# First attention regrouped: quarter steps of turns, scores, value products, in a kernel of two attention and two expert layers

**Profiler page.** How to read it: one execution, slowest core, us unless ns; L and a number is a source line. 1 busy time by engine, 2 the same in 40 slices (tenths; PEclk the granted TensorE clock), 3 DMA queues, 4 the chain that set the end, 5 groups by cost and what they waited for, 6 DMA issues and landing times. The chain is left out here.

```text
span 3658.0 us, 85065 instructions
## 1 busy us (share of the span) xinstructions
PE 3051.3 (83%) x29797; PEld 1640.3 (45%) x29798; DVE 2289.5 (63%) x4549; ACT 2078.5 (57%) x2939; POOL 1507.4 (41%) x901
## 2 busy tenths in 40 slices
PE   7945999999999999999999999972695299997374
PEld 4622555555555555555555555542473023332253
DVE  5754766676676676676676667752465487873343
ACT  4534766676676676676676667740473156665111
POOL 4523555555555565555555555524203300100113
PEclk9976999999999999999999999985797589998587
DMA  6955212221221221221221222123112433321312
GB/s 210 312 178 112 57 42 65 69 55 46 72 52 40 72 55 44 65 59 39 67 57 42 64 69 51 41 67 115 49 52 74 119 68 65 64 56 32 95 49 66
DMA packets 269460, 274.80 MB, mean 75 GB/s; under 512 B 51224, under 2 KB 233016, under 8 KB 269112
## 3 DMA queue, kind: packets, MB, share of 16 engines
q1 hardware_dynamic: 255632, 240.65, 25.5%
q10 hardware_dynamic: 7360, 16.81, 1.5%
q0 software_dynamic: 6144, 12.60, 1.2%
HBM read 187.02 MB, written 82.34 MB: 74 GB/s over the span
## 5 line engine op out<-in xcount | busy, mean ns | idle before, releaser
L1079 POOL TENSOR_TENSOR attention_prob<-attention_prob,attention_side 128x1024 f32<-128x1024 f32 x512 | 1149.4, 2245 | 950.8 <-ACT attention_prob L1165 950.8
L1224 DVE CUSTOM_DVE_ANT_0 attention_prob<-attention_s_ps,attention_away 128x1601 f32<-128x1601 f32 x512 | 935.0, 1826 | 320.2 <-PE attention_s_ps L1101 296.2
L1120 PE MATMUL attention_t_ps<-ident,attention_prob 128*128 128x128 f32 (+1 forms) x6656 | 1113.6, 292 | 0.2 <-ACT attention_turned_sb L1176 0.2
L1176 ACT COPY attention_turned_sb<-attention_t_ps 128x512 f32<-128x512 f32 x1024 | 601.2, 587 | 618.5 <-PE attention_t_ps L1120 618.5
L1120 PEld LDWEIGHTS attention_t_ps<-ident,attention_prob 128*128 128x128 f32 (+1 forms) x6656 | 727.8, 144 | 359.1 <-issue 354.0
L1165 ACT ACTIVATE attention_prob<-attention_prob,attention_lowest 128x1601 f32<-128x1601 f32 x512 | 837.1, 1635 | 24.8 <-DVE attention_lowest L1224 24.8
L1139 PE MATMUL attention_o_ps<-attention_turned_sb,attention_values 128*8 128x128 f32 x13312 | 679.5, 277 | 3.6 <-DVE attention_turned_sb L1238 3.6
L1238 DVE TENSOR_TENSOR attention_turned_sb<-attention_t_ps,attention_side_t 128x512 f32<-128x512 f32 (+1 forms) x640 | 441.9, 690 | 282.4 <-PE attention_t_ps L1120 264.5
L1101 PE MATMUL attention_s_ps<-attention_keys,attention_queries 48*128 48x512 bf16 (+1 forms) x2048 | 462.2, 347 | 86.4 <-issue 42.8
L837 DVE CUSTOM_DVE_ANT_0 attention1late_waste<-attention1late_a_ps,attention1late_away 128x449 bf16<-128x449 f32 x512 | 298.3, 625 | 57.6 <-PE attention1late_a_ps L709 54.2
L800 ACT ACTIVATE attention1late_prob<-attention1late_b_ps 128x1024 f32<-128x1024 f32 (+1 forms) x256 | 261.8, 1023 | 115.8 <-PE attention1late_b_ps L740 109.1
(11 more groups left out here) (212 smaller groups left out, 2713.6 us busy)
## 6 DMA issues: line engine op xcount, KB each, us to landing
attention_mask<-in_mask SPq DMA_DIRECT2D x32, 800.5 KB, 5.0
k_stack<-context_part SPq DMA_DIRECT2D x48, 400.2 KB, 6.5
attention_keys<-k_stack SPq DMA_DIRECT2D x128, 150.1 KB
attention_side<-in_side SPq DMA_DIRECT2D x32, 512.0 KB, 6.2
v_rows<-context_v_stage SPq DMA_DIRECT2D x16, 832.0 KB, 5.8
attention_values<-v_rows SPq DMA_DIRECT2D x64, 208.0 KB, 2.5
attention_keys<-k_stack SPq DMA_DIRECT2D x128, 100.1 KB
context_ctx_t<-in_ctx_t ACTq DMA_DIRECT2D x14, 800.5 KB, 7.9
```

The lines of the kernel that those rows point to most:

```text
L1079: nc.gpsimd.tensor_tensor(prob[:, slot, 0:GT * P], prob[:, slot, 0:GT * P], side[:, qt], ALU.mult).then_inc(weighted, 1)
L1120: last = nc.tensor.transpose(t_ps[0:m, (s * KT + pos) % NBANK, j * P:(j + 1) * P], prob[:, (s * HG + j) % NSLOT, kt * P:kt * P + m], ident[:])
L1176: nc.scalar.copy(turned_sb[0:m, (s * KT + pos) % NPT], t_ps[0:m, (s * KT + pos) % NBANK]).then_inc(out_by_act, 1)
L1224: nc.vector.tensor_tensor_reduce(prob[:, (s * HG + j) % NSLOT], scores(u), away[:, qt], 1.0, 3e38, ALU.add, ALU.min, lowest[:, u:u + 1]).t ...
```

**Starting point.**

| what | value |
|---|---|
| median of 3 runs | 3653.4 us (3652.9 to 3657.08) |
| the profiled execution's own time | 3659.76 us |
| its span | 3658.0 us |
| busy: PE, DVE, ACT, POOL | 83%, 63%, 57%, 41% of the span |
| granted PE clock, mean | 0.894 of full speed |
| first attention, first to last step's end | 360.7 to 2440.8 us |
| 1400 to 1512 us: PE, DVE, ACT, POOL busy | 111.29, 81.45, 82.16, 66.00 of 112 us, clock 1.00 |
| 1520 to 1532 us (from one batch entry to the next) | PE busy 6.96 of 12 us, clock 0.64 |

**Task.**

```python
logits = jnp.einsum('bhqd,bhkd->bhqk', q, k) / jnp.sqrt(jnp.asarray(dh, q.dtype))
neg = (1.0 - mask.astype(q.dtype)) * -1000000000.0
logits = logits + neg[:, None, :, :]
attn = jax.nn.softmax(logits, axis=-1)
attn = attn * group_prob[:, None, :, :]
out = jnp.einsum('bhqk,bhkd->bhqd', attn, v)
out = out.transpose(0, 2, 1, 3).reshape(query.shape[0], -1, H * dh)
return out @ wo_k + wo_b
```

**Patch.** The first attention gets a function of its own. The loop over batch entries is written out. A step has four quarters with 3, 3, 3 and 4 chunks, and every engine walks the quarters by one list. PE turns a quarter's chunks one after the other, makes the scores of one unit (8 ahead), then multiplies the values of the quarter before. ACT copies its chunks out and then does the unit's exponential; DVE copies its chunks out and then does the unit's mask and minimum. The keys lie in two halves of 801 on two groups of partitions, so that a unit's scores are two pairs of products. Turned chunks and the step's end share a ring of three PSUM banks (`TRING`); the mask is prepared by POOL, and the step's output is fetched by DVE.

```diff
+    HALF = -(-S2 // 2)
+    WIDE = 2 * HALF
+    CUTS = ((0, BANK), (BANK, HALF))
+    ORDER = (0, 1, 8, 2, 3, 9, 4, 5, 10, 6, 7, 11, 12)
+    GROUP = ((0, 3), (3, 6), (6, 9), (9, KT))
...
+    AHEAD = 8
+    NSLOT = 12
+    NPT = 8
+    TRING = 3
...
+    def by_act(kt):
+        return kt < GT
...
+    def walk(unit=None, turn=None, value=None, collect=None, turn_o=None, rows=None, project=None, unit_late=False, unit_mid=False):
+        for n in range(AHEAD):
+            if unit:
+                unit(n)
+        for q in range(4 * TSTEPS + 4):
+            step, j = divmod(q, 4)
+            if unit and not unit_late and not unit_mid and q + AHEAD < TUNITS:
+                unit(q + AHEAD)
+            if turn and step < TSTEPS:
+                for pos in range(*GROUP[j]):
+                    turn(step * KT + pos)
+            if step and j == 1 and turn_o:
+                turn_o(step - 1)
+            if step and j == 2 and step % NG == 0 and rows:
+                rows(step // NG - 1)
+            if step and j == 3 and step % NG == 0 and project:
+                project(step // NG - 1)
+            if unit and unit_mid and q + AHEAD < TUNITS:
+                unit(q + AHEAD)
+            if value and 0 < q <= 4 * TSTEPS:
+                was, i = divmod(q - 1, 4)
+                for pos in range(*GROUP[i]):
+                    value(was * KT + pos)
+            if unit and unit_late and q + AHEAD < TUNITS:
+                unit(q + AHEAD)
+            if step and j == 0 and collect:
+                collect(step - 1)
+
+    banks = []
+    walk(turn=lambda n: banks.append(("chunk", n)), turn_o=lambda n: banks.append(("o", n)),
+         rows=lambda n: banks.append(("rows", n)), project=lambda n: banks.append(("project", n)))
+    bank_number = {what: n for n, what in enumerate(banks)}
...
+            @block.tensor
...
+                def free_bank(kind, i):
+                    n = bank_number[kind, i]
+                    if n >= TRING:
+                        was, at = banks[n - TRING]
+                        if was == "chunk" and by_act(chunk_at(at)[2]):
+                            pe.wait_ge(out_by_act, outs(at))
...
+                    return n % TRING
...
+                def unit(n):
...
+                    if n:
+                        pe.wait_ge(masked, n)
+                    for n0, n1 in CUTS:
+                        for half in range(2):
+                            rows = slice(half * 64, half * 64 + ROWS)
+                            last = nc.tensor.matmul(s_ps[:, half, n0:n1], queries[rows, qt, h, :], keys[rows, h, n0:n1], start=True, stop=True)
+                    last.then_inc(scored, 1)
+                def turn(n):
...
+                    bank, m = free_bank("chunk", n), key_width(kt)
+                    for j in range(HG):
+                        last = nc.tensor.transpose(t_ps[0:m, bank, j * P:(j + 1) * P], prob[:, (step * HG + j) % NSLOT, kt * P:kt * P + m], ident[:])
+                    last.then_inc(turned, 1)
...
+                def turn_o(step):
+                    pe.wait_ge(o_out, step + 1)
+                    bank = free_bank("o", step)
+                    nc.tensor.transpose(t_ps[:, bank, 0:P], o_sb[:], ident[:]).then_inc(o_turned, 1)
...
+                walk(unit, turn, value, None, turn_o, rows, project, unit_mid=True)
+            @block.scalar
+            def _(act):
+                def unit(n):
+                    act.wait_ge(masked, n + 1)
...
+                def turn(n):
+                    step, pos, kt = chunk_at(n)
+                    if not by_act(kt):
+                        return
+                    act.wait_ge(turned, n + 1)
...
+                walk(unit, turn, None, None, None, rows, None, unit_late=True)
+            @block.vector
...
+                    dve.wait_ge(scored, n + 1)
+                    dve.nop(nofuse=True)
+                    nc.vector.tensor_tensor_reduce(prob[:, n % NSLOT].rearrange("p (a k) -> p a k", a=2), s_ps[:, :, 0:HALF],
+                                                   away[:, qt].rearrange("p (a k) -> p a k", a=2), 1.0, 3e38,
+                                                   ALU.add, ALU.min, lowest[:, u:u + 1]).then_inc(masked, 1)
...
+                walk(unit, turn, None, collect, turn_o, None, project, unit_late=True)
...
 def attention_phase(nc, kept, w, layer, k_stack, v_rows, q_stack, x_rows, x_new_rows,
                     first=0, late=None):
...
+    if layer == 0:
+        return weighed_attention(nc, kept, w, k_stack, v_rows, q_stack, x_rows, x_new_rows)
```

More of the change, by code:

```diff
@@ L860, in _, with weighed_attention, key_width, where @@
                     walk(unit, None, None, None, turn, None, project)
+def weighed_attention(nc, kept, w, k_stack, v_rows, q_stack, x_rows, x_new_rows):
+    ident, gates = kept["ident"], kept["gates"]
+    GT = 8
+    HALF = -(-S2 // 2)
[3 more added lines that the diff above has]
+    GROUP = ((0, 3), (3, 6), (6, 9), (9, KT))
+    NA, NV = GT, KT - GT
+    TSTEPS = B * STEPS
+    TUNITS = B * UNITS
+    AHEAD = 8
+    NSLOT = 12
+    NPT = 8
+    TRING = 3
+    FAR = 1e30
+    def key_width(kt):
+        return P if kt < KT - 1 else TAIL
+    def where(step):
+        b, s = divmod(step, STEPS)
+        return b, s // NG, s % NG
+    def chunk_at(n):
+        step, pos = divmod(n, KT)
+        return step, pos, ORDER[pos]
+    def by_act(kt):
+        return kt < GT
+    def outs(n):
+        step, pos, kt = chunk_at(n)
+        return step * (NA if by_act(kt) else NV) + sum(by_act(k) == by_act(kt) for k in ORDER[:pos]) + 1
+    def walk(unit=None, turn=None, value=None, collect=None, turn_o=None, rows=None, project=None, unit_late=False, unit_mid=False):
[29 more added lines that the diff above has]
+    bank_number = {what: n for n, what in enumerate(banks)}
+    def bank_of(kind, i):
+        return bank_number[kind, i] % TRING
+    with ExitStack() as ctx:
+        c = Chip(nc, ctx, "attention0")
+        keys, queries = c.sb("keys", [P, H, HALF + 1], BF16), c.sb("queries", [P, QT, H, P], BF16)
+        values = c.sb("values", [P, NG, KT, 32])
+        mask, away = c.sb("mask", [P, S2], I32), c.sb("away", [P, QT, WIDE])
+        side, side_t = c.sb("side", [P, QT, GT * P]), c.sb("side_t", [P, QT, KT - GT, P])
+        prob = c.sb("prob", [P, NSLOT, WIDE])
+        lowest, total, inverse = c.sb("lowest", [P, UNITS]), c.sb("total", [P, UNITS]), c.sb("inverse", [P, UNITS])
+        turned_sb = c.sb("turned_sb", [P, NPT, BANK])
+        o_sb, o_rows, o_t = c.sb("o_sb", [P, P]), c.sb("o_rows", [P, P]), c.sb("o_t", [P, P])
+        wo, bo = c.sb("wo", [P, P]), c.sb("bo", [P, P])
+        x_old, x_new = c.sb("x_old", [P, QT, P]), c.sb("x_new", [P, QT, P])
+        s_ps, t_ps, o_ps = c.ps("s_ps", [P, 2, 2 * BANK]), c.ps("t_ps", [P, TRING, BANK]), c.ps("o_ps", [P, BANK])
+        weights_in, bias_made, o_cleared, pads_made = (c.sem(n) for n in ("weights_in", "bias_made", "o_cleared", "pads_made"))
+        keys_in = [c.sem(f"keys_in{g}") for g in range(NG)]
+        values_in = [c.sem(f"values_in{g}") for g in range(NG)]
+        queries_in, side_in, side_t_in, x_in, x_stored = (
+            [c.sem(f"{n}{q}") for q in range(QT)] for n in ("queries_in", "side_in", "side_t_in", "x_in", "x_stored"))
+        mask_in, away_made, x_ready = c.sem("mask_in"), c.sem("away_made"), c.sem("x_ready")
+        scored, masked, exped, weighted = (c.sem(n) for n in ("scored", "masked", "exped", "weighted"))
+        turned, out_by_act, out_by_dve, valued = (c.sem(n) for n in ("turned", "out_by_act", "out_by_dve", "valued"))
+        o_out, o_turned, inverse_made, o_normed = (c.sem(n) for n in ("o_out", "o_turned", "inverse_made", "o_normed"))
+        rows_turned, rows_out, projected, finished = (c.sem(n) for n in ("rows_turned", "rows_out", "projected", "finished"))
+        with nc.Block() as block:
+            @block.sync
+            def _(sp):
+                sp.dma_start(wo[:], w["wo0"]).then_inc(weights_in, 16)
+                sp.dma_start(bo[:], w["bo0"].partition_broadcast(P)).then_inc(weights_in, 16)
+                def load_mask(i):
+                    b, qt = divmod(i, QT)
+                    if i:
+                        sp.wait_ge(away_made, i)
+                    sp.dma_start(mask[:], w["mask0"][b, qt * P:(qt + 1) * P]).then_inc(mask_in, 16)
+                def load_queries(b, qt):
+                    if b:
+                        sp.wait_ge(scored, (b - 1) * UNITS + (qt + 1) * NG * HG)
+                    at = b * S + qt * P
+                    for half in range(2):
+                        sp.dma_start(queries[half * 64:half * 64 + ROWS, qt],
+                                     q_stack[0, :, :, at:at + P].rearrange("h r q -> r h q")).then_inc(queries_in[qt], 16)
+                def load_keys(b, g):
+                    if b:
+                        sp.wait_ge(scored, (b - 1) * UNITS + (NG + g + 1) * HG)
+                    h = g * HG
```

(246 more changed lines are left out.)

**Effect.** The edit cost 2.3% of the run time.

The changed kernel takes 3741.2 us (median of 4 runs, 3730.8 to 3746.06) beside 3654.4 us before (median of 4 runs): a ratio of 1.0233, 95% interval 1.0209 to 1.0257. It is slower, by 87 us, where 3905 us had been forecast, with a range of 3810 to 4020. The profiled execution took 3730.8 us, with a span of 3729.0 us.

A forecast was written before the change was run, and what follows sets the result against it. The prediction took one chain through ACT, PE and DVE to bound the first attention: 17.4 us a step, plus 0.3 and 0.7, gives 18.4 against 16.4; over 127 steps 255 us more, so 3905 us, range 3810 to 4020.

The forecast's parts named there:

- one chain: Second and fourth quarters: nothing overlaps from exponential to exponential, PE's scores standing behind a blocked transpose; 5.5 and 5.8 us.
- The shape: Quarters of a step: second 5.5 us, fourth 5.8, first and third 3.0 each; every fourth step adds about 2.9.
- exponential to ACT's first copy: Second and fourth quarters: ACT reaches the copy only after the exponential of the quarter before, 1.73 us.
- first copy to PE's turn or transpose: Second and fourth quarters: ACT's copy that frees the bank, 0.59 us, then 0.23 to PE.
- turn to scores: Fourth quarter: PE's turn of the fourth chunk, 0.65 us, ahead of the scores.
- step-end transpose to scores: Second quarter: one transpose of 0.33 us in place of the turn, making the quarter 5.5 us.
- scores to minimum: Second and fourth quarters: 1.00 us, about 0.6 by estimate if the two halves of the scores run side by side.
- DVE's own copy, fourth quarter, added: DVE's copy before the minimum adds about 0.3 us to a step of 17.4 us.
- minimum to exponential: Second and fourth quarters: from DVE's minimum to ACT's exponential, 2.04 us.
- two copies by ACT: First and third quarters: bound by ACT, two copies and an exponential, 3.0 us each.
- a way upward: If PE's clock falls in its longer waits, the time goes further up; no size given.
- The way to the other side: Copies get ahead of the exponential; engines need some 12 to 13 us a step; with 13.8, near 3320 us.

**Why the kernel became slower, and why by 87 us and not by 250.**

**The main cause.** The prediction said that the three banks for turned chunks tie the engines into one chain: in the second and fourth quarter of a step PE needs a bank a second time, ACT empties it only after its exponential, and PE's next scores, DVE's minimum and the next exponential all stand behind that. This is what happens. With the chunks reordered so that DVE and not ACT empties those banks, and nothing else altered, the kernel took 3384.2 us in place of 3741.2, faster than the 3654.4 us before the change. With PE's scores ahead of its turns and DVE's minimum ahead of its copies, so that neither stands behind a late bank, it took 3101.1 us. With the chain opened in this way the same change gains 553 us on the kernel before: the gaps between batch entries are gone, and PE has less work (it was shown busy for 3051 us of the profiled execution before and for 2655 in the changed kernel). With the chain closed, a step takes 0.7 us more than before in three of four and 1.9 us more in the fourth, about 130 us in all, and quarters that run longer than their kind add 62 us; about 110 us of gaps came off. That makes some 80 us, and the steps of the two profiled executions differ by 77 us (2156.7 and 2080.1).

**The shape was right.** Of the four quarters of a step two were forecast long, 5.5 and 5.8 us, and two short, 3.0 us each, with 2.9 us more in every fourth step; measured were 5.11, 5.40, 2.74 and 2.72, with 2.7 us more.

**The step that failed: the terms of the chain were too long.** The sum was 18.4 us a step; 17.0 were measured. The first attention had taken 16.4 us a step before, so the error of 1.4 us is more than half of the forecast difference of 2.0. Term by term, forecast and then measured from start to start in one step:

| term | forecast, us | measured, us |
|---|---|---|
| exponential to ACT's first copy | 1.73 | 1.63 to 1.64 |
| first copy to PE's turn or transpose | 0.82 | 0.61 to 0.71 |
| turn to scores | 0.65 | 0.59 |
| step-end transpose to scores | 0.33 | 0.23 |
| scores to minimum | 0.6 | 0.67 |
| DVE's own copy, fourth quarter, added | 0.3 | 0.04 |
| minimum to exponential | 2.04 | 1.86 to 1.87 |
| two copies by ACT | about 1.2 | 1.05 |

Only the estimate from scores to minimum was short. In a step the exponentials were long by 0.4 us in all, the two pairs of copies that bound the short quarters by about 0.3, minimum to exponential twice by 0.17, the two ways from ACT's copy to PE by 0.3 together and DVE's own copy by 0.26. Most of this has one reason: durations were added where the next start was wanted. In these rows an instruction's end often lies behind the start of the next one on its engine. ACT's two copies last 0.575 us each in the mean and fill 1.05 us, an overlap of 0.10. The Trainium skill, in "ScalarE: Activation LUTs", section "What ACT_TABLE_LOAD costs", gives about 93 ns by which back-to-back ACTIVATEs overlap; the trace agrees. Two terms were long for other reasons. The 2.04 us from minimum to exponential came from a place where ACT was busy with another copy (of the step's output, the last row here, from the kernel before); one unit earlier the same distance is 1.88 us, and the changed kernel has 1.86 to 1.87:

```profile
1501.42 1.82 DVE L1224 CUSTOM_DVE_ANT_0 attention_prob<-attention_s_ps,attention_away 128x1601 f32<-128x1601 f32 x1 [0.46 <-PE attention_s_ps L1101]
...
1503.30 1.63 ACT L1165 ACTIVATE attention_prob<-attention_prob,attention_lowest 128x1601 f32<-128x1601 f32 x1
...
1507.77 0.27 ACT L1181 COPY attention_o_sb<-attention_o_ps 128x128 f32<-128x128 f32 x1
```

DVE's own copy runs beside the scores (from 1493.41 to 1494.10 in the trace of the changed kernel) and so delays the minimum by 0.04 us and not by 0.3. The gain from scores in two halves was nearly as estimated: PE goes on 0.45 us after their start, beside 0.78 before, and the minimum starts after 0.67 us, forecast at 0.6.

**What was left out hid part of the error.** The sum had no term for PE's clock, which the prediction named only as a way upward. In the profiled execution of the changed kernel, the busy times of PE, PEld, DVE, ACT and POOL by stretches of 5 us, with the granted clock in the third column from the end:

```profile
1505.00:1510.00 5.00, 2.98 (x41) 2.10 (x41) 2.53 (x3) 2.83 (x6) 2.00 (x1) 1.00 0.01 3
1510.00:1515.00 5.00, 3.93 (x39) 2.62 (x40) 2.78 (x4) 1.88 (x5) 2.35 (x1) 0.74 0.26 53
...
1520.00:1525.00 5.00, 3.81 (x40) 3.17 (x41) 2.09 (x4) 2.57 (x5) 2.35 (x1) 0.76 0.00 0
...
1530.00:1535.00 5.00, 4.53 (x80) 3.26 (x80) 3.59 (x5) 2.28 (x3) 2.36 (x1) 1.00 0.41 78
```

PE waits 2.1, 2.0 and 1.9 us for banks that ACT empties, up to 1506.06, 1511.07 and 1521.19, in the step with the row transpose and the projection and at the start of the next. The granted clock falls twice from 2.4 to 1.2 GHz, for some 3 us each time (in slices of 1 us it is 0.50 at 1513 to 1515 and at 1523 to 1526), twelve transposes then take 2.41 and 2.82 us in place of 1.53, and the short quarters hit by it take up to 4.3 us in place of 2.7. Summed over all quarters that are longer than their kind, this is 62 us, 0.5 us a step; no run held the clock up, so that all of it is the clock's is not shown. Without it the forecast would have been still further off: 16.0 in most steps and 18.7 in every fourth make 16.7 in the mean. (The mean of 17.0 also has the last two steps, 9.8 and 7.3 us, in which no scores are left.) That the miss was no larger is thus partly luck.

**The way to the other side** that the prediction named, ACT no longer standing in the loop, with 13.8 us a step and 3320 us, was not taken by the changed kernel. Its altered forms come near it or pass it: 14.2 us and 3384 us with DVE freeing the bank, 12.1 us and 3101 us with PE's scores and DVE's minimum both put first.

**One order alone makes it worse.** I had expected PE's scores ahead of the turns to gain some 110 us, and DVE's minimum ahead of its copies to change nothing. They cost 482 and 341 us. PE hands DVE two things in a quarter, scores and turned chunks, and waits for DVE to empty the banks of both. This is read from the timelines and agrees with all four combinations: if both engines take the two in the same order, the work of one engine on the first overlaps with that of the other on the second; if they take them in opposite orders, that overlap is gone, and scores, turns, copy and minimum run one after the other: 4.2 to 4.6 us in the quarters that had taken 2.7.

**What to carry to other kernels.**

When engines with fixed orders share a ring of buffers, follow a buffer round: who empties it, what stands ahead of that in this engine's order, and whether that in turn waits for what the buffer blocks. "Perfetto Trace Analysis" of the Trainium skill, section "Optimization Strategy", says that the same gap coming back on an engine can mean too few buffers in SBUF or PSUM for the next tile; here the gap was there, 516 us of it, and it went with the same three banks once the order was right. Where two engines feed each other, try a change of both orders and not of one alone: here either alone cost 482 or 341 us and both together gained 640. Price a chain by starts, from one instruction to the next, at a place where no third piece of work lies between.

**What the runs showed that I had not expected.**

- The order of the two engines is worth more than any other term here. With the same instructions, the same banks and the same loads, the changed kernel took 3741 us, with PE's scores first 4224, with DVE's minimum first 4082 and with both 3101 us.
- PE's clock followed the waits. In the kernel with both orders turned round the granted clock was 1.00 from 400 to 1880 us, with PE shown busy for 1464 of 1480 us. In the changed kernel it was 0.95 in the mean from 400 to 2500 us, with PE shown busy for 1585 of 2100 us (the row below); with PE's scores first and nothing else altered it was 0.88 from 400 to 2400 us, at 1374 us busy of 2000.

```profile
400.00:2500.00 2100.00, 1584.66 (x21288) 1124.78 (x21288) 1360.70 (x1988) 1319.98 (x1990) 1122.62 (x550) 0.95 0.25 55
```
